# Score-weight products on VectorE instead of TensorE, fewer warming products, a shorter last normalisation, and new orders at both ends

**Profiler page.** The page is one execution under the profiler, slowest core; times in us unless marked ns, Lnnn a source line. Parts: engine busy times, 40 slices in busy tenths (PEclk is TensorE's granted clock), DMA queues, the critical chain, the costliest instruction groups (busy, mean ns, idle before and its releaser), DMA issues.

```text
span 368.4 us, 8020 instructions
## 1 busy us (share of the span) xinstructions
PE 356.7 (97%) x2361; PEld 314.3 (85%) x2361; DVE 308.3 (84%) x893; ACT 271.4 (74%) x608; POOL 217.3 (59%) x363
## 2 busy tenths in 40 slices
PE   8989999999999999999999999999999999999992
PEld 8967888888888888888888888888888888888881
DVE  1498488998899889888898998889889988897795
ACT  1688967778787767887877778788778787755544
POOL 1263536677656647767664677676646664571544
PEclk9999999999999999999999999999999999999998
DMA  6985496555665695557666466666565634433323
GB/s 192 385 269 155 125 216 187 167 130 165 190 210 183 179 133 169 157 174 206 189 187 183 92 177 174 192 197 194 178 179 137 179 72 112 104 56 45 29 87 142
DMA packets 69733, 59.84 MB, mean 162 GB/s; under 512 B 43472, under 2 KB 45648, under 8 KB 69712
## 3 DMA queue, kind: packets, MB, share of 16 engines
q1 hardware_dynamic: 63472, 49.89, 51.6%
q10 hardware_dynamic: 6240, 9.71, 7.3%
HBM read 43.26 MB, written 8.45 MB: 140 GB/s over the span
## 4 chain that ended last, share of the span: by engine, by line
PE 74%; DVE 11%; ACT 4%; POOL 4%; DMA 3%; issue 2%; ACTq 0%; POOLq 0%; DVEq 0%; SPq 0%
PE p L394 18%; PE pX L439 12%; PE pU L449 12%; PE pY L384 11%; PE pX L394 9%; PE pY L371 9%; DVE bn L890 2%; PE pU L517 2%; DMA pair_all<-pair_row 2%; DVE H L953 2%; ACT X L575 1%; DVE X L876 1%; POOL E L770 1%; DMA pair_row<-scores 1%; PE pY L363 1%
## 5 line engine op out<-in xcount | busy, mean ns | idle before, releaser
L394 PE MATMUL p<-Wh,XT 128*128 128x256 f16 x512 | 93.4, 272 | 0.0
L770 POOL TENSOR_TENSOR E<-E,adj_in 128x512 f32<-128x512 f32 x32 | 40.8, 1275 | 65.8 <-ACT E L581 65.8
L394 PE MATMUL p<-Wl,XT 128*128 128x256 f16 x256 | 69.5, 271 | 0.0
L384 PE MATMUL pY<-y,E 128*128 128x257 f32 x248 | 59.5, 382 | 1.9 <-POOL E L770 1.0
L439 PE MATMUL pX<-G,E 128*128 128x257 f32 x256 | 61.0, 381 | 0.0
L774 POOL TENSOR_TENSOR E<-E,adj_in 128x512 f32<-128x512 f32 x32 | 46.3, 1447 | 24.3 <-ACT E L612 24.3
L647 ACT ACTIVATE res<-H,shift,rstd 128x256 f32<-128x256 f32 x62 | 33.8, 592 | 33.9 <-POOL shift L730 33.9
L449 PE MATMUL pU<-U,E 128*128 128x256 f32 x248 | 58.7, 379 | 0.0
L394 PEld LDWEIGHTS p<-Wh,XT 128*128 128x128 f16 x512 | 49.5, 97 | 7.0
L384 PEld LDWEIGHTS pY<-y,E 128*128 128x128 f32 x248 | 46.2, 196 | 7.2 <-POOL E L770 1.6
L439 PEld LDWEIGHTS pX<-G,E 128*128 128x128 f32 x256 | 48.2, 196 | 4.6
(11 more groups left out here) (125 smaller groups left out, 759.7 us busy)
## 6 DMA issues: line engine op xcount, KB each, us to landing
xT_in<-in_xT SPq DMA_DIRECT2D x32, 256.0 KB, 5.7
adj_rows<-in_adj SPq DMA_DIRECT2D x32, 256.0 KB, 6.3
adj_in<-in_adjT SPq DMA_DIRECT2D x32, 256.0 KB, 6.1
x_in<-in_x SPq DMA_DIRECT2D x32, 256.0 KB, 5.9
result<-res ACTq DMA_DIRECT2D x31, 256.0 KB, 2.7
pair_all<-pair_row SPq DMA_DIRECT2D x28, 256.0 KB, 5.2
W<-in_Wk ACTq DMA_DIRECT2D x1, 768.0 KB, 12.0
pair_all<-last_row SPq DMA_DIRECT2D x4, 128.0 KB, 4.0
```

The lines of the kernel that those rows point to most:

```text
L384: last = nc.tensor.matmul(bank[:, t, 0:D + 1], E0[:, g.slot, j, t:N:T], y[:, g.slot, j, :], start=(j == 0), stop=(j == T - 1))
L394: last = nc.tensor.matmul(bank[:, t, 0:hi - lo], XT[:, g.slot, xp, t, c, :], wp[:, c, lo:hi], start=(n == 0), stop=(n == 3 * C - 1))
L770: nc.gpsimd.tensor_tensor(E0[:, g.slot], E0[:, g.slot], adj_in[:, g.place], ALU.mult).then_inc(E0_ready, 1)
```

**Old kernel.**

| what | value |
|---|---|
| median of three runs | 370.98 us |
| the profiled execution's own time | 370.49 us |
| its span | 368.4 us |
| TensorE products busy | 356.7 us (97%) |
| VectorE busy | 308.3 us (84%) |
| ScalarE busy | 271.4 us (74%) |
| GpSimd busy | 217.3 us (59%) |
| loads and stores, first six of 40 slices | 192, 385, 269, 155, 125, 216 GB/s |

**Reference program.**

```python
def layer0(x, adj, w, a):                       # each of 32 graphs, 256 x 256
    s = (x @ w) @ a
    A = tanh((s[:, None] + s[None, :]) / 8) * 8
    A = exp(where(A >= 0, A, 0.1 * A)) * adj
    A = A / A.sum(-1, keepdims=True) * adj.sum(-1, keepdims=True)
    return A @ x @ w

def layer1(X, A, Wv, bv, aw, ab, Wk, bk):
    Xw = X @ Wv + bv
    sj, si = Xw @ aw[:256, 0], Xw @ aw[256:, 0]
    t = A * exp(leaky_relu(sj[None, :] + si[:, None] + ab[0], 0.2))
    t = t / (t.sum(-1, keepdims=True) + 1e-12)
    H = 0
    for k in range(3):
        H, X = H + X @ Wk[k] + bk[k], t @ X
    return relu(H)

x = layernorm(x + layer0(x, adj, w, a))
x = layernorm(x + layer1(x, adj, Wv, bv, aw, ab, Wk, bk))
```

**Change tried.** v, and the products of the biases, are now computed by VectorE with multiply-and-reduce instructions. Its operands are Wv by rows and aw and bv spread over all partitions by their loads, and `c_bias` keeps three columns. TensorE's `weigh_v` and VectorE's `keep_v` go. Fourteen warming products are left of seventeen. For the halves of the last graph, VectorE subtracts the mean and multiplies by the inverse deviation in one instruction, after both halves' statistics; GpSimd no longer computes a shift, and ScalarE's `finish_halves` goes. The written-out orders of all five engines in the prologue and the epilogue are new; the loop's are as before.

```diff
-            def weigh_v(g, bank_sem, ahead=0):
-
-                freed(pe, g, bank_sem, ahead)
-                pe.wait_ge(bias_products_ready, 1)
-                for c in range(C):
-                    for o in range(C):
-                        nc.tensor.matmul(v_bank[:, c, :], wvT[:, o, c * P:(c + 1) * P], aw_column[:, o, :],
-                                         start=(o == 0), stop=(o == C - 1))
-                for o in range(C):
-                    last = nc.tensor.matmul(v_bank[:, C, :], ones[:, :], bv_aw[:, o, :],
-                                            start=(o == 0), stop=(o == C - 1))
-                last.then_inc(v_weighed, 1)
...
-            stay_warm(17)
+            stay_warm(14)
...
-                      (spread_s0, 1, None), (weigh_v, 0, None), (spread_s0, 2, None), (embed, 3, y_kept, -2),
-                      (attend0, 0), (spread_s0, 3, v_kept, -3), (turn_top, 0, tanh0, 0), (attend0, 1),
-                      (embed, 4, h_ready, -4), (spread_top, 0, top_scaled, 0), (attend0, 2),
...
+                      (spread_s0, 1, None), (embed, 3, y_kept, -2), (attend0, 0), (spread_s0, 2, None),
+                      (spread_s0, 3, None), (attend0, 1), (turn_top, 0, tanh0, 0), (embed, 4, h_ready, -4),
+                      (spread_top, 0, top_scaled, 0), (attend0, 2), (turn_first, 0, tanh0, 2), (embed, 5),
...
-                      (weights0, -3), (weights1, -1), (hop1, -2, U_ready, -1), (hop2, -3), (weights0, -2), (hop2, -2),
-                      (hop1, -1, U_ready, -1), (weights0, -1), (hop2_halves, -1)), B)
...
+                      (weights0, -3), (hop2, -4), (hop1, -3), (weights0, -2), (hop1, -2, U_ready, -1), (hop2, -3),
+                      (weights1, -1), (hop1, -1, U_ready, -1), (hop2, -2), (weights0, -1), (hop2_halves, -1)), B)
...
-            act.dma_start(wvT[:, :, :], WvT.rearrange("(c p) d -> p c d", p=P)).then_inc(ld_const, 16)
-            act.dma_start(aw_column[:, :, :], aw_columns).then_inc(ld_const, 16)
-            act.dma_start(bv_column[:, :], bv_columns).then_inc(ld_const, 16)
+            act.dma_start(wv[:, :, :], Wv.rearrange("(c p) o -> p c o", p=P)).then_inc(ld_const, 16)
+            act.dma_start(aw_all[:, :, :], aw.rearrange("(s d) o -> o s d", s=2).to_broadcast([P, 2, D]))\
+                .then_inc(ld_const, 16)
+            act.dma_start(bv_all[:, :], bv[None, :].to_broadcast([P, D])).then_inc(ld_const, 16)
...
-            def finish_halves(g):
-
-                landed(act, stored, g, 1)
-                for t in range(T):
-                    act.wait_ge(half_shift, t + 1)
-                    nc.scalar.activation(res[:, g.slot, t, :], H[:, g.slot, t, :], ACT.Identity,
-                                         bias=shift1[:, g.slot, t:t + 1], scale=rstd1[:, g.slot, t:t + 1])\
-                        .then_inc(half_res, 1)
...
-                    nc.gpsimd.tensor_tensor(shift1[:, g.slot, t:t + 1], zeros[:, 0:1], mv1[:, g.slot, t, 0:1],
-                                            ALU.subtract).then_inc(half_negated, 1)
...
-                    pool.wait_ge(half_negated, t + 1)
-                    pool.wait_ge(half_rstd, t + 1)
-                    nc.gpsimd.tensor_tensor(shift1[:, g.slot, t:t + 1], shift1[:, g.slot, t:t + 1],
-                                            rstd1[:, g.slot, t:t + 1], ALU.mult).then_inc(half_shift, 1)
...
+            def constant_products(i):
+
+                for c in range(C):
+                    nc.vector.tensor_tensor_reduce(product[:, C * (i + 1) + c, :], wv[:, c, :], aw_all[:, i, :],
+                                                   1.0, 0.0, ALU.mult, ALU.add, v[:, c, i:i + 1])
+                chained(nc.vector.tensor_tensor_reduce(product[:, 3 * C + i, :], bv_all[:, :], aw_all[:, i, :], 1.0,
+                                                       0.0, ALU.mult, ALU.add, c_bias[:, i:i + 1]))
+
+            def products_sj():
                 dve.wait_ge(ld_const, 16 * 4)
...
+                constant_products(0)
+
+            def products_si():
+                constant_products(1)
...
-            def keep_v():
-
-                dve.wait_ge(v_weighed, 1)
-                chained(nc.vector.tensor_copy(v[:, :, :], v_bank))
-                chained(nc.vector.tensor_tensor(c_bias[:, :], v[:, C, 0:1], v[:, C, 1:2], ALU.add))
-                nc.vector.memset(s1_bias[:, :, 0], 0.0).then_inc(v_kept, 1)
...
+            def bias_of_s1():
+                chained(nc.vector.tensor_tensor(c_bias[:, 2:3], c_bias[:, 0:1], c_bias[:, 1:2], ALU.add))
...
             def last_rows(g):
                 for t in range(T):
                     half_rows(g, t)
+                landed(dve, stored, g, 1)
+                for t in range(T):
+                    dve.wait_ge(half_rstd, t + 1)
+                    nc.vector.tensor_scalar(res[:, g.slot, t, :], H[:, g.slot, t, :], mv1[:, g.slot, t, 0:1],
+                                            rstd1[:, g.slot, t:t + 1], ALU.subtract, ALU.mult).then_inc(half_res, 1)
...
-            straight(((s0_column, 0), (s0_column, 1), (bias_products, None), (leaky0, 0), (s0_column, 2), (leaky0, 1),
-                      (keep_v, None), (largest_entries, None), (s0_column, 3), (leaky0, 2), (residual0, 0),
...
+            straight(((s0_column, 0), (s0_column, 1), (products_sj, None), (leaky0, 0), (products_si, None),
+                      (s0_column, 2), (bias_of_s1, None), (leaky0, 1), (s0_column, 3), (largest_entries, None),
+                      (residual0, 0), (leaky0, 2), (stats0, 0), (leaky0, 3), (moments0, 0), (residual0, 1),
...
-                      (add_V1, -3), (stats1, -5), (stats1, -4), (moments1, -5), (moments1, -4), (keep_V0, -3),
-                      (add_V1, -2), (leaky1, -1), (residual1, -3), (relu_add, -3), (keep_V0, -2), (stats1, -3),
-                      (residual1, -2), (relu_add, -2), (add_V1, -1), (moments1, -3), (stats1, -2), (keep_V0, -1),
...
+                      (keep_V0, -2), (leaky1, -1), (add_V1, -2), (residual1, -3), (relu_add, -3), (stats1, -3),
+                      (moments1, -3), (add_V1, -1), (residual1, -2), (relu_add, -2), (keep_V0, -1), (stats1, -2),
                       (moments1, -2), (last_rows, -1)), B)
```

More of the change, by code:

```diff
@@ L28, with graph_layers_kernel @@
 EXPONENT = 0x7F800000
-def graph_layers_kernel(nc, x, xT, adj, adjT, w, a, WvT, bv_columns, aw_columns, ab, Wk, bk, out):
+def graph_layers_kernel(nc, x, xT, adj, adjT, w, a, Wv, bv, aw, ab, Wk, bk, out):
     B, N, D = x.shape
@@ L59, in graph_layers_kernel @@
         a_all = sb("a_all", [P, D])
[L60 to L63, removed]
+        wv = sb("wv", [P, C, D])
+        aw_all = sb("aw_all", [P, 2, D])
+        bv_all = sb("bv_all", [P, D])
         ab_all = sb("ab_all", [P, 1])
@@ L67, in graph_layers_kernel @@
         W = sb("W", [P, K, C, D])
-        v = sb("v", [P, C + 1, 2])
+        v = sb("v", [P, C, 2])
         Wh = sb("Wh", [P, C, K * D + 2], F16)
@@ L78, in graph_layers_kernel @@
         down = sb("down", [P, K + 1])
-        c_bias = sb("c_bias", [P, 1])
+        c_bias = sb("c_bias", [P, 3])
         s1_bias = sb("s1_bias", [P, T, 2])
@@ L86, in graph_layers_kernel @@
         zeros = sb("zeros", [P, T])
-        weight_parts = ((W[:, 2], 2, 0, D), (v[:, 0:C, :], 3, D, D + 2), (W[:, 1], 1, D + 2, 2 * D + 2),
+        weight_parts = ((W[:, 2], 2, 0, D), (v[:, :, :], 3, D, D + 2), (W[:, 1], 1, D + 2, 2 * D + 2),
                         (W[:, 0], 0, 2 * D + 2, 3 * D + 2))
@@ L338, in _ @@
                       (next_x, 2), (next_rows, 3), (next_adj, 3), (next_x, 3), (next_xT, 4), (next_xT, 5),
-                      (next_x, 4), (next_xT, 6), (next_xT, 7), (next_rows, 4), (send_s0, 4), (next_rows, 5),
-                      (next_rows, 6), (next_x, 5), (next_adj, 4)))
+                      (next_xT, 6), (next_xT, 7), (send_s0, 4), (next_rows, 4), (next_x, 4), (next_rows, 5),
+                      (next_x, 5), (next_adj, 4), (next_rows, 6)))
             steady(sp, ((next_rows, 1), (spread_pair, 4), (turn, 6), (send_pair, 3), (next_xT, 0), (next_x, 2),
                         (next_adj, 3)))
[L343 to L347, removed]
+            straight(((next_x, -2), (next_adj, -3), (spread_pair, -4), (turn, -6), (send_pair, -3), (next_adj, -2),
+                      (spread_pair, -3), (send_pair, -2), (next_rows, -1), (next_adj, -1), (turn, -5),
+                      (spread_pair, -2), (turn, -4), (next_x, -1), (send_pair, -1), (spread_pair, -1),
+                      (send_last, -4), (turn, -3), (spread_last, -4), (turn, -2), (send_last, -3), (turn, -1),
+                      (send_last, -2), (spread_last, -3), (spread_last, -2), (send_last, -1), (spread_last, -1),
+                      (store_halves, -1)), B)
         @block.tensor
@@ new lines, in _ @@
+                      (spread_s0, 3, None), (attend0, 1), (turn_top, 0, tanh0, 0), (embed, 4, h_ready, -4),
+                      (spread_top, 0, top_scaled, 0), (attend0, 2), (turn_first, 0, tanh0, 2), (embed, 5),
```

(82 more changed lines are left out.)

31 lines of the change are left out of this document (2 added, 29 removed).

**Predicted.** TensorE was taken to bound the kernel's middle, with the loop unchanged. From 370.98 us, 1.1 us at the start and 1.3 us at the end came off, giving 368.6 us; predicted 368.5 us, range 366.0 to 371.3.

**Effect.** New time over old: 1.0061, so slower.

The kernel after takes 372.66 us (median of five runs, 372.60 to 373.07), the kernel before 370.81 us in the same rounds (369.64 to 371.90). The ratio is 1.0061, 95% interval 1.0042 to 1.0079: slower by 0.6 per cent, where I had forecast a gain of the same size.

What follows compares the result with a forecast made beforehand.

Steps and rivals of the forecast that it cites:

- Work taken from a TensorE that never stood still is won: Start: score weights' products held TensorE from 13.92 to 15.18 us; removing them was claimed to gain 1.26 us.
- The warming: Start: three fewer warming products, about 0.40 us each, offer 1.2 us if weight column and first xT are there; 0.8 counted.
- The loads' price: Start: 384 KB more for spread vectors delays the loads behind by an estimated 1.0 us; 1.0 us taken back with VectorE's work.
- VectorE's price: Start: six reductions at 0.43 us, 2.6 us, less copy and sums; part falls in waits, part delays largest entries, residuals, scales.
- The end: After the loop: about 1.3 us gained, from the wait for U and the last half's shorter path.
- TensorE's wait for U: Last hop: TensorE stood 0.67 us for U; a product in between and U made before the older residual should remove it.
- The last normalisation: Last half's path: shift and its hand-over go and VectorE's pass is shorter, about 0.6 us gained.
- My strongest way to the other side: VectorE's longer start and larger loads delay scales and first residuals: start loses 2.5 us, new end gives nothing; 373.0 us.

**Why the prediction was wrong.**

The main cause of the measured outcome is the start: with the new start and the old end the kernel took 373.17 us against 371.08 us, 1.0050 times before (1.0032 to 1.0069), and the whole change 1.0061 times. In the traces of before and after 2.05 us of the 2.3 us of longer span are lost before the loop's first embedding (60.21 us before, 62.26 us after). Below, "before" and "after" are the two kernels, the embedding of a graph is its x @ w, and xT is its transposed input, which the embedding needs.

- **"Work taken from a TensorE that never stood still is won."** This is the step that failed. I saw TensorE busy through 20 us and booked 0.8 us of warming and 1.26 us of score-weight products as gain. TensorE did start the first attention 1.36 us earlier (16.09 against 17.45 us), and 4 us later nothing was left of it: graph 1's attention started at 19.99 us against 19.93 us. Graph 4's embedding, at 21.82 us before, can't start before its xT lands behind a burst of loads, and there already TensorE's weight load waited 0.30 us for it. The kernel before with 14 warming products and half of the score-weight products measured 1.0005 times before (0.9983 to 1.0026), and that embedding still started at 21.95 us, after a wait of 0.49 us for its load. By the mean spans that lighter kernel was 0.7 us shorter, so a small gain isn't excluded; a gain of 1.1 us or more in the time is. But that embedding isn't the whole bound either: with VectorE's normalisation of the last halves as the only change it started at 23.25 us, and the kernel took 0.9988 times before.
- **The warming.** I took 0.40 us for one of the warming products, the average of the seventeen, so 1.2 us for three. The first embedding started 0.50 us earlier (7.30 against 7.80 us), and a wait of 0.66 us for graph 2's xT at 12.05 us used that up. The row of the warming isn't steady either: seventeen took 6.73 us in the trace of before and 5.42 us in the trace with VectorE's normalisation alone.
- **The loads' price.** I took back 1.0 us for the 384 KB and VectorE's work together. With the load alone, added to the kernel before and read by nobody, the kernel took 373.30 us against 370.42 us, 1.0061 times: about 0.0061 x 370.4 = 2.3 us (2.9 us by the medians). There part of the way led over Wk, whose late landing held VectorE's search for the largest entries (from which the scales of the weights come) for 1.57 us. In the kernel after VectorE reaches those entries at 17.91 us without a wait, and the load shows as waits for xT of 0.66 us (graph 2) and 0.58 us (graph 4) instead.
- **VectorE's price.** I took 0.43 us for each product and 2.6 us in all. Alone they take 0.42 us. What I had left out is GpSimd: in these traces an operation of VectorE on two operands in SBUF that starts while GpSimd works on two of its own doesn't end before GpSimd's does. In the kernel after two sums of one column each took 1.03 and 1.19 us, beside a multiplication that began at 14.46 us and the making of `w_low`, which the new order moved to 15.84 us; a third sum took 0.15 us. The kernel before has such a sum too, 1.05 us long at 15.79 us, but behind graph 1's leaky step. After, graph 1's leaky step stood behind them and started at 17.23 us (14.99 us before), and TensorE waited 1.09 us for that graph. With the products in the old orders two of them took 1.51 and 1.48 us, and the kernel 1.0156 times before. The Trainium skill, SBUF — State Buffer, "Who interferes with whom", says that a VectorE instruction with two SBUF inputs contends with a GpSimd instruction that reads SBUF, and that the ports they share are an exclusive lock; this case's rows agree, 1.5 us against 0.42 us.
- **The orders of the start, which I didn't price.** The reduction of the largest entries over the partitions now stands behind five more steps of VectorE, the last of them graph 4's score column. VectorE worked almost without a gap from 17.23 us until then, so its own queue and not graph 4's load set the time: the reduction ran at 24.92 us (20.86 us before), TensorE waited 1.45 us for the diagonal that is made from it, and graph 2's attention started 1.6 us late. The transpose of graph 1 is now kept behind one more step of ScalarE, at 37.60 us (34.64 us before), and TensorE waited 1.35 us for it. With TensorE's products and the small loads put back into these orders, and the new end, the kernel was as long, 1.0076 times before (1.0048 to 1.0103), with waits at the same places. How the 0.50 per cent is shared by load, held VectorE steps and orders was read from the traces, not separated by an edit each.
- **The end.** I forecast 1.3 us, 0.67 us of it from TensorE's wait for U (the input of the second hop) ahead of the last halves. That wait did go from its place, but another of 0.50 us for an earlier U came at 352.20 us; from the loop's first embedding to the last graph's first half it took 299.4 us before and 299.6 us after. The last normalisation was shorter: from the last statistics to the end of the normalisation 1.88 us before (364.32 to 366.20 us) and 1.43 us after (367.03 to 368.46 us), 0.45 us where I had said 0.6. But the older graph's residual now comes later, at 360.73 us (356.83 us before), and more of VectorE's steps stand ahead of the last graph: it began the residual of the last graph's first half at 363.86 us, 1.0 us after that half's products (361.84 + 1.03 us), against 0.35 us before. The forecast gain of 1.3 us didn't appear: VectorE's halves alone measured 0.9988 (0.9967 to 1.0010), the orders alone 0.9999 (0.9981 to 1.0017). Both together with the old start measured 1.0064 (1.0041 to 1.0086), as much as the whole change. No run explains this, and it leaves open how much of the loss is the end's.

My strongest way to the other side, a start that loses 2.5 us through VectorE and the loads with an end that gives nothing, was in the main the one that came: the traces lose 2.05 us before the loop, and the kernel took 372.66 us. I had priced it at 373.0 us, though 370.98 + 2.5 is 373.5 us, and had given "slower" a chance of 0.09. That way lacked the hold by GpSimd and the cost of the orders.

**What to carry to other kernels.**

A busy engine at the start of a kernel need not be the bound of the start: find which instruction waits for a load, and price a relief only up to that instruction. Before work moves to VectorE, look at what GpSimd does in those microseconds, and count the new operands' bytes against everything queued behind them. When an order is rewritten, check for each small step what it now stands behind: here one reduction behind five more steps of VectorE kept TensorE waiting for 1.45 us. A wait that an order removes can come back at another place, as the wait for U did; look for it there before booking the gain.

**What the runs showed of the hardware.**

- The hold between VectorE and GpSimd is whole: a multiply-and-reduce of 0.42 us became 1.50, 1.48, 1.51 and 1.48 us, in two kernels, each time for an instruction that began within work of GpSimd on two operands in SBUF, 1.3 to 1.7 us long.
- TensorE's clock fell behind a standstill in the start. With VectorE's products in the old orders TensorE stood 2.53 us, and the granted clock was 0.50 (1.2 GHz) for about 3 us behind it. With graph 1's leaky step moved ahead it stood 3.00 us, until 28.92 us, and the clock was 0.50 from 32 to 40 us, in the slowest of that kernel's four executions. The waits of the kernel after, at most 1.45 us each, left it at 1.00 (2.4 GHz), and so did one of 1.82 us in the kernel with TensorE's products put back.
- Instruction fetches of 16 KB run on the same DMA engines as the loads. In three traces whose start was that of the kernel before, one such fetch lay between 20 and 22 us, and graph 4's embedding started at 23.02, 23.16 and 23.25 us; in the kernel before and in the one with a lighter TensorE none lay there, and it started at 21.82 and 21.95 us. With TensorE's products put back into the new orders a fetch lay between 19 and 20 us, and the embedding started at 22.92 us. The Trainium skill, Runtime: NRT & Kernel Launch, "Instruction fetch mechanics", calls the cost of such a boundary mostly hidden; these traces suggest that it isn't where a load is awaited. No run moved the fetch by itself, so this is a reading and not shown, and in the trace with 23.25 us graph 2's xT was awaited too (0.86 us at 12.17 us), long before the fetch. The three kernels with before's start and these late embeddings measured 0.9999, 1.0064 and 0.9988 times before.
